# Loading a group's source list ahead of its edge attributes in a two-layer graph network

## The chip, the cores and the metric

The kernel runs on one core of one Trainium2 chip. The metric is device time in microseconds (us): the median of three runs, 1938.66 us before the change (1938.27 to 1946.21). TensorE (PE), VectorE (DVE), ScalarE (ACT) and GpSimd (POOL) compute or gather; SyncE (SP) only issues plain DMAs in this part of the program.

## The reference

Two message-passing layers over 2,500 nodes with 256 features and 80,000 edges that are sorted by their target node. Each layer is followed by a residual and a layer norm. The change touches the second layer alone:

```python
ei = jnp.concatenate([x[src], edge_attr], axis=-1)      # 80000 x (256 + 64)
core = jnp.maximum(ei @ W1 + b1, 0.0) @ W2 + b2
gate = jax.nn.sigmoid(ei @ Wg + bg)
msg = gate * core
agg = jax.ops.segment_sum(msg, dst, num_segments=x.shape[0])
out = agg + x                                           # then layer norm, gamma, beta
```

## The kernel before, in words

The first layer writes, for every node, a row of `node_table`: x1 @ [W1 | Wg] of its 256 features, with the biases. The second layer therefore gathers a finished 512-wide row for each edge instead of x[src], and only the product with the 64 edge attributes is left to be added.

Edges are cut into 125 groups of 5 tiles of 128 edges (640 edges). Two tiles make a chunk, so a group is two and a half chunks. Four groups make a quad (10 chunks): after each quad PE adds its messages by target node (line 791) and VectorE waits for that. All engines run the same list of ticks, one per chunk, each with its own fixed lead or lag. There is no scheduler: each engine's order is the order of the code, and semaphores tie them together.

For group g the kernel does this, with the lines of the profile:

- SP loads the transposed edge attributes twice, into partitions 0 to 63 and 64 to 127 of `edge_f` (line 359: two DMAs of 160 KB), and the 640 source indices into `src_slot` (line 364: 2.5 KB). Both buffers have two slots, so group g writes where group g-2 was.
- POOL reads `src_slot` and issues five gathers from `node_table` into `rows` (line 429), one per tile. `rows` has ten slots, so a gather of group g waits until VectorE has made the messages of the tiles two groups back (`msg_ready`).
- ACT copies `edge_f` into `edge_r` (line 558, `split_hi`). It waits for `edge_in`, which both halves of the edge load raise. In ACT's order this copy stands three ticks ahead of the group's first chunk, behind lines 592 (`h_hi`), 601 (sigmoid) and 606 (bias) of that tick.
- VectorE subtracts, so that the lower half of `edge_r` holds the rounding rest (line 1134, `split_lo`, two instructions, each raising `edge_split` by one). It stands behind line 1206 (`h_lo`), which needs ACT's `h_hi` of the same tick.
- PE multiplies `edge_r` by the edge weights (lines 819, 824, 825, `edge_products`), one tick ahead of the chunk; at a group's first chunk it waits for both `edge_split`. Ahead of it in PE's order stands `turn_rows` (line 836), which waits for the gathered rows; behind it `second_product` (lines 850 to 852), then the sums.

SP's order decides when the loads of group g leave:

```python
if not (static(g) and g < 2):
    sp.wait_ge(edge_split, 2 * (g - 1))
# two edge loads
if not (static(g) and g < 2):
    for j in range(GROUP):
        sp.wait_ge(row_in[q * GROUP + j], 16 * i)
# load of the source list
```

`edge_split` at 2(g-1) says that VectorE is through with the edge attributes of group g-2. `row_in` at 16i says that all five gathers of group g-2 have landed, so that its indices are no longer needed. During the first 80 groups of this loop SP also loads one tile of nodes (`f_x`, then `f_xb`, 125 KB) after each odd group, for the end of the kernel. One DMA queue carries all that SP issues; the gathers of POOL use another, on the same 16 DMA engines.

In the text below S(g) is the issue of group g's source list and E(g) that of its two edge loads.

Of the kernel before, what the change touches and what calls it, by code (L numbers as in the profile page):

```python
# [13 lines left out]
GROUP = 5  # L14
# [12 lines left out]
def build(nc, x, xT, src, dst, etype, edge_T, basis, comp, loop_w, bias0,  # L27
# [26 lines left out]
    with ctx:  # L54
        def sb(name, shape, dt=F32):
            return ctx.enter_context(nc.sbuf_tensor(name, shape, dt))

        def sem(name):
            return ctx.enter_context(nc.semaphore(name))
# [11 lines left out]
        src_slot = sb("src_slot", [P, RING0, GROUP], I32)  # L71
# [101 lines left out]
        src1_in = [sem(f"src1_in{q}") for q in range(2)]  # L173
        edge_in = [sem(f"edge_in{q}") for q in range(2)]
        edge_hi, edge_split = sem("edge_hi"), sem("edge_split")
        row_in = [sem(f"row_in{q}") for q in range(2 * GROUP)]
# [17 lines left out]
        def static(v):  # L194
            return isinstance(v, int)

        def rounds(eng, ring, step):


            for q in range(ring):  # L200
                step(q, q, 0)
            with eng.Fori(1, G // ring) as i:
                for q in range(ring):
                    step(q, ring * i + q, i)
            for q in range(G % ring):
                step(q, G - G % ring + q, G // ring)
# [45 lines left out]
        def in_batch(b):  # L252
            return slice(BATCH * b, BATCH * (b + 1))
# [78 lines left out]
        def nodes(n):  # L332
            return bass.ds(n * NODE_TILE, NODE_TILE)
# [4 lines left out]
        @block.sync  # L338
        def _(sp):
            sp.dma_start(dst_i[:, :], dst).then_inc(edges_in, 16)  # L340
            sp.dma_start(typ_i[:, :], etype).then_inc(edges_in, 16)
            sp.dma_start(comp_bc[:, :],
                         comp.rearrange("(o r) b -> o (r b)", o=1).to_broadcast([P, NR * NB])).then_inc(edges_in, 16)

            def load_src0(q, g, i):
                if not (static(g) and g < RING0):
                    sp.wait_ge(x_in[q], 16 * GROUP * i)
                sp.dma_start(src_slot[:, q, :], src[g, :, :]).then_inc(src0_in[q], 16)

            rounds(sp, RING0, load_src0)  # L350

            sp.wait_ge(layer0_summed, 1)
            sp.wait_ge(staged, NT)

            def load_edges(q, g, i):
                if not (static(g) and g < 2):
                    sp.wait_ge(edge_split, 2 * (g - 1))
                for half in range(2):
                    sp.dma_start(edge_f[half * DE:(half + 1) * DE, q, :],
                                 edge_T[:, bass.ds(g * GE, GE)]).then_inc(edge_in[q], 16)  # L360
                if not (static(g) and g < 2):
                    for j in range(GROUP):
                        sp.wait_ge(row_in[q * GROUP + j], 16 * i)
                sp.dma_start(src_slot[:, q, :], src[g, :, :]).then_inc(src1_in[q], 16)

            def by_tile(rows_dram):
                return rows_dram.rearrange("(n p) d -> p n d", p=NODE_TILE)

            def load_nodes(to, rows_dram, n, landed):
                sp.dma_start(to[0:NODE_TILE, bass.ds(n, 1), :].rearrange("p o d -> p (o d)"),  # L370
                             rows_dram[nodes(n), :]).then_inc(landed, 16)

            for q in range(2):
                load_edges(q, q, 0)
            sp.wait_ge(x1_out, 16 * NT)
            sp.wait_ge(xb_out, 16 * NT)
            with sp.Fori(1, NT + 1) as i:
                for q in range(2):
                    load_edges(q, 2 * i + q, i)
                load_nodes(f_x, x1_dram, i - 1, x1_in)  # L380
            with sp.Fori(NT + 1, 2 * NT + 1) as i:
                for q in range(2):
                    load_edges(q, 2 * i + q, i)
                load_nodes(f_xb, xb_dram, i - (NT + 1), xb_in)
            with sp.Fori(2 * NT + 1, PAIRS) as i:
                for q in range(2):
                    load_edges(q, 2 * i + q, i)
            load_edges(0, G - 1, PAIRS)

            for b in range(BATCHES):  # L390
                sp.wait_ge(out_by_act, BATCH // 2 * (b + 1))
                sp.wait_ge(out_by_pool, BATCH // 2 * (b + 1))
                sp.dma_start(by_tile(out)[:, in_batch(b), :], f_x[0:NODE_TILE, in_batch(b), :]).then_inc(out_done, 16)
            sp.wait_ge(out_done, 16 * BATCHES)
# [916 lines left out]
```

## Time and profile before

| What | Value |
|---|---|
| Median of three runs | 1938.66 us (1938.27 to 1946.21) |
| The profiled execution | 1938.66 us, of it span of the trace 1936.7 us |
| PE busy | 1554.5 us, 80% of the span |
| POOL busy | 1232.1 us, 64% |
| VectorE busy | 1145.5 us, 59% |
| ACT busy | 698.0 us, 36% |
| Gathers of layer 2 (line 429) | 625, issue to landing 5.5 us |
| Edge loads (line 359) | 250, issue to landing 4.8 us |

The second layer runs from about 838 us to 1880 us of the span. A shape like 128x512 is partitions by elements. An idle time is shown in square brackets behind an instruction, with what ended it. Of two edge loads that SP issues together the timeline shows one row, marked x2.

### The profile page before, as it was taken

The numbers are of one execution on the slowest core, as the hardware profiler recorded it, in microseconds if no ns is written. First come the engines' busy times: TensorE is split into PE (matmuls) and PEld (weight loads), VectorE is DVE, ScalarE is ACT, GpSimd is POOL, SyncE is SP. The second block draws the span as 40 slices with busy tenths as digits, with TensorE's granted clock in tenths as the row PEclk, the third lists the DMA queues.
The fourth block names the chain that finished last, engine by engine and source line by source line (L and its number), as shares of the span: only waits on it lengthen the run. The fifth ranks groups of instructions, "written<-read, shape, count | busy, mean of one in ns | idle before, by whom it ended". The sixth has DMA issues, their size and how long they took to land.

```text
span 1936.7 us, 38206 instructions
## 1 busy us (share of the span) xinstructions
PE 1554.5 (80%) x12004; PEld 1419.8 (73%) x12004; DVE 1145.5 (59%) x2456; ACT 698.0 (36%) x1213; POOL 1232.1 (64%) x1272
## 2 busy tenths in 40 slices
PE   4666577667686667779999999999999999999980
PEld 3655566556576556668888988988888888888970
DVE  5344344344434444347777767677777777777766
ACT  3000000000000000035565656565556566665653
POOL 7777777777777777645565555555555555555533
PEclk8888797898778888789999999999999999999995
DMA  5344444344344444358777777777777777776731
GB/s 162 103 123 117 112 125 123 107 121 124 107 123 120 117 116 123 107 165 219 201 207 203 213 206 208 208 207 205 202 208 206 204 200 203 200 207 196 209 93 53
DMA packets 160649, 312.37 MB, mean 161 GB/s; under 512 B 66382, under 2 KB 81827, under 8 KB 160583
## 3 DMA queue, kind: packets, MB, share of 16 engines
q0 software_dynamic: 80000, 245.84, 44.3%
q1 hardware_dynamic: 64157, 49.97, 10.4%
q10 hardware_dynamic: 16426, 15.82, 2.8%
q8 instruction: 24, 0.39, 0.1%
q14 instruction: 42, 0.34, 0.1%
HBM read 298.71 MB, written 12.80 MB: 161 GB/s over the span
## 4 chain that ended last, share of the span: by engine, by line
POOL 30%; PE 30%; issue 18%; DVE 11%; DMA 7%; DVEq 3%; POOLq 0%; ACT 0%; SPq 0%; ACTq 0%
POOL x_rows L411 28%; PE bank L819 5%; DMA rows<-node_table,src_slot 5%; PE bank L852 4%; PE bank L850 4%; PE bank L851 4%; PE bank L791 4%; PE bank L836 3%; DVE h_lo L1206 3%; DVEq L974 3%; DVE edge_r L1134 2%; PE bank L824 2%; PE bank L825 2%; POOL rows L429 2%; DVE msg L1191 1%
## 5 line engine op out<-in xcount | busy, mean ns | idle before, releaser
L429 POOL DMA_INDIRECT rows<-node_table,src_slot x625 | 591.9, 947 | 456.9 <-issue 205.5
L411 POOL DMA_INDIRECT x_rows<-in_x,src_slot x625 | 617.3, 988 | 193.2 <-issue 188.0
L722 PE MATMUL bank<-whot,x_rows 128*128 128x128 f32 x2500 | 409.5, 336 | 254.5 <-DMA x_rows<-in_x,src_slot 233.8
L722 PEld LDWEIGHTS bank<-whot,x_rows 128*128 128x128 f32 x2500 | 388.3, 246 | 294.5 <-issue 188.9
L852 PE MATMUL bank<-w_hi,h_lo 128*128 128x256 f32 x1250 | 348.8, 279 | 0.0
L850 PE MATMUL bank<-w_hi,h_hi 128*128 128x256 f32 x1250 | 347.6, 278 | 0.2 <-ACT bank L606 0.2
L851 PE MATMUL bank<-w_lo,h_hi 128*128 128x256 f32 x1250 | 347.5, 278 | 0.0
L1191 DVE TENSOR_TENSOR msg<-rows,bank 128x512 f32<-128x512 f32 x313 | 214.4, 685 | 196.7 <-PE bank L791 103.8
L592 ACT ACTIVATE h_hi<-bank 128x512 fp32r<-128x512 f32 x313 | 185.8, 594 | 225.2 <-PE bank L836 223.0
L601 ACT ACTIVATE rows<-rows 128x512 f32<-128x512 f32 x313 | 197.7, 632 | 190.3 <-DVE rows L1203 189.7
L1023 DVE TENSOR_TENSOR sumT<-sumT,bank 128x256 f32 x125 | 52.7, 422 | 351.0 <-PE bank L722 335.6
L1203 DVE TENSOR_TENSOR rows<-bank,rows 128x512 f32<-128x512 f32 x313 | 214.0, 684 | 65.2 <-PE bank L825 31.0
L851 PEld LDWEIGHTS bank<-w_lo,h_hi 128*128 128x128 f32 x1250 | 234.8, 188 | 0.0
L850 PEld LDWEIGHTS bank<-w_hi,h_hi 128*128 128x128 f32 x1250 | 234.5, 188 | 0.4 <-issue 0.4
L852 PEld LDWEIGHTS bank<-w_hi,h_lo 128*128 128x128 f32 x1250 | 234.7, 188 | 0.0
L819 PE MATMUL bank<-edge_r,we_hi 128*128 128x256 f32 x626 | 188.9, 323 | 51.9 <-DVE edge_r L1134 51.9
L1206 DVE SCALAR_TENSOR_TENSOR h_lo<-bank,h_hi 128x512 fp32r<-128x512 f32 x313 | 212.7, 680 | 3.6 <-ACT h_hi L592 3.4
L836 PE MATMUL bank<-ident,rows 128*128 128x128 f32 x1250 | 195.2, 276 | 11.6 <-DMA rows<-node_table,src_slot 11.3
L606 ACT ACTIVATE bank<-b_bc 128x512 f32<-128x512 f32 x313 | 182.7, 584 | 0.0
L819 PEld LDWEIGHTS bank<-edge_r,we_hi 128*128 128x128 f32 x626 | 118.8, 190 | 66.2 <-issue 55.7
L836 PEld LDWEIGHTS bank<-ident,rows 128*128 128x128 f32 x1250 | 142.7, 141 | 30.3 <-DMA rows<-node_table,src_slot 17.0
L819 PE MATMUL bank<-edge_r,we_lo 128*128 128x256 f32 x626 | 162.6, 282 | 0.0
(98 smaller groups left out, 1861.3 us busy)
## 6 DMA issues: line engine op xcount, KB each, us to landing
edge_f<-in_edge_T SPq DMA_DIRECT2D x250, 160.0 KB, 4.8
x_rows<-in_x,src_slot POOLq DMA_INDIRECT x625, 2.8
rows<-node_table,src_slot POOLq DMA_INDIRECT x625, 5.5
node_table<-table_s ACTq DMA_DIRECT2D x20, 250.0 KB
src_slot<-in_src SPq DMA_DIRECT2D x250, 2.5 KB, 1.8
xT_s<-in_xT ACTq DMA_DIRECT2D x20, 125.0 KB
x_rows<-x_s ACTq DMA_DIRECT2D x20, 125.0 KB
x_beta_rows<-xb_s ACTq DMA_DIRECT2D x20, 125.0 KB
```

What stands on the lines that cost most here:

```text
L411: pool.indirect_dma_start(out=x_rows[:, q * GROUP + j, :], out_offset=None, in_=x, in_offset=bass.IndirectOffsetOnAxis(ap=src_slot[:, q, j ...
L429: pool.indirect_dma_start(out=rows[:, ten, :], out_offset=None, in_=h_table, in_offset=bass.IndirectOffsetOnAxis(ap=src_slot[:, q, j:j + 1 ...
L601: act.activation(gates, gates, ACT.Sigmoid).then_inc(gate_ready, 1)
L722: last = pe.matmul(bank[5 + slot][:, c * NB * WIN:(c + 1) * NB * WIN], x_rows[:, q * GROUP + j, c * P:(c + 1) * P], whot[:, slot, j, :, :] ...
L819: pe.matmul(bank[ten % 2][:, c * 2 * P:(c * 2 + width) * P], part[:, c * P:(c + 1) * P], edges, start=(c == 0 and part is we_hi), stop=Fal ...
L836: last = pe.matmul(bank[ten % 2][:, to:to + P], rows[:, at + j, c * P:(c + 1) * P], ident[:, :], is_transpose=True, start=False, stop=(j = ...
L850: pe.matmul(to, hi, w2_hi[:, c, :], start=False, stop=False, skip_group_check=True)
L851: pe.matmul(to, hi, w2_lo[:, c, :], start=False, stop=False, skip_group_check=True)
L852: last = pe.matmul(to, lo, w2_hi[:, c, :], start=False, stop=(c == C - 1), skip_group_check=True)
L1191: dve.tensor_tensor(msg[:, msg_slots(u, ten), :], rows[:, row_slots(u, ten)[1], D:2 * D], by_edge(4, u, ten), ALU.mult).then_inc(msg_ready, 1)
L1203: dve.tensor_tensor(gates, by_edge(2, u, ten), gates, ALU.add).then_inc(pre_ready, 1)
L1206: dve.scalar_tensor_tensor(out=h_lo[:, half, :, 0:wide], in0=pre_turned(u, ten), scalar=0.0, in1=h_hi[:, half, :, 0:wide].bitcast(F32), op ...
```

## The change

The two halves of `load_edges` change places: the wait on the gathered rows and the load of the source list come first, the wait on `edge_split` and the two edge loads second. No DMA, no wait and no other engine's instruction is added or dropped. Line numbers move a little: after the change the source list is loaded at line 359 and the edges at line 363.

```diff
             def load_edges(q, g, i):
                 if not (static(g) and g < 2):
+                    for j in range(GROUP):
+                        sp.wait_ge(row_in[q * GROUP + j], 16 * i)
+                sp.dma_start(src_slot[:, q, :], src[g, :, :]).then_inc(src1_in[q], 16)
+                if not (static(g) and g < 2):
                     sp.wait_ge(edge_split, 2 * (g - 1))
                 for half in range(2):
                     sp.dma_start(edge_f[half * DE:(half + 1) * DE, q, :],
                                  edge_T[:, bass.ds(g * GE, GE)]).then_inc(edge_in[q], 16)
-                if not (static(g) and g < 2):
-                    for j in range(GROUP):
-                        sp.wait_ge(row_in[q * GROUP + j], 16 * i)
-                sp.dma_start(src_slot[:, q, :], src[g, :, :]).then_inc(src1_in[q], 16)
```

The body of SP's first loop of the second layer (one even and one odd group, then a tile of nodes; here `x_rows` is the DRAM tensor of layer 1's result), before:

```order
L359 ISA [waits edge_split]
L359 DMA edge_f<-in_edge_T 64x640 x2
L363 REGISTER_ALU
L364 DMA src_slot<-in_src 128x5 [waits row_in3,row_in2,row_in4,row_in1,row_in0]
L357 REGISTER_ALU
L359 ISA [waits edge_split]
L359 DMA edge_f<-in_edge_T 64x640 x2
L364 DMA src_slot<-in_src 128x5 [waits row_in8,row_in7,row_in9,row_in6,row_in5]
L370 ISA
L370 REGISTER_ALU
L370 DMA f_x<-x_rows 125x256
```

The same body after the change:

```order
L359 ISA [waits row_in3,row_in2,row_in4,row_in1,row_in0]
L359 DMA src_slot<-in_src 128x5
L361 ISA
L363 DMA edge_f<-in_edge_T 64x640 [waits edge_split]
L363 DMA edge_f<-in_edge_T 64x640
L359 ISA [waits row_in8,row_in7,row_in9,row_in6,row_in5]
L359 DMA src_slot<-in_src 128x5
L361 REGISTER_ALU
L363 DMA edge_f<-in_edge_T 64x640 [waits edge_split]
L363 DMA edge_f<-in_edge_T 64x640
L370 ISA
L370 REGISTER_ALU
```

Each pair of edge loads now stands behind the `row_in` wait of its own group instead of ahead of it, and the tile of nodes stands behind the odd group's edge loads instead of ahead of the next even group's.

The end of SP's list, the last group (124) and the stores, in one piece of the difference:

```order
-L359 DMA edge_f<-in_edge_T 64x640 [waits edge_split]
-L359 DMA edge_f<-in_edge_T 64x640
-L364 DMA src_slot<-in_src 128x5 [waits row_in3,row_in2,row_in4,row_in1,row_in0]
+L359 DMA src_slot<-in_src 128x5 [waits row_in3,row_in2,row_in4,row_in1,row_in0]
+L363 DMA edge_f<-in_edge_T 64x640 [waits edge_split]
+L363 DMA edge_f<-in_edge_T 64x640
```

The same three instructions stand there in the new order; what follows them on SP is unchanged.

## Rows read from the trace of the kernel before

**Rows 1.** Windows: length, each engine's busy us, PEclk, DMA share, GB/s; layer 2's middle.

```profile
870.00:1226.00 356.00, 336.46 (x3063) 316.07 (x3062) 261.23 (x496) 213.75 (x379) 204.85 (x216) 1.00 0.75 208
```

**Rows 2.** Waits, 860 to 1900 us: total us, times, longest.

```profile
POOL rows L429 <- DVE msg L1191: 200.7, 102, 4.4
PE bank L819 <- DVE edge_r L1134: 48.7, 30, 1.8
POOL rows L429 <- DMA src_slot<-in_src: 21.5, 29, 3.1
```

**Rows 3.** Waits of SP's own queue, same stretch.

```profile
SPq L363 <- DMA rows<-node_table,src_slot: 610.4, 241, 5.6
SPq L359 <- DVE edge_r L1134: 92.7, 79, 3.3
```

**Rows 4.** Timeline of SP, groups 59 to 63: start us, length us, instruction.

```profile
1316.30 0.34 SPq L364 DMA_DIRECT2D src_slot<-in_src  x1
...
1320.15 1.14 SPq L359 DMA_DIRECT2D edge_f<-in_edge_T  x2
1326.45 0.34 SPq L364 DMA_DIRECT2D src_slot<-in_src  x1
1327.58 1.14 SPq L359 DMA_DIRECT2D edge_f<-in_edge_T  x2
1334.26 0.34 SPq L364 DMA_DIRECT2D src_slot<-in_src  x1
...
1336.07 1.14 SPq L359 DMA_DIRECT2D edge_f<-in_edge_T  x2
1343.05 0.34 SPq L364 DMA_DIRECT2D src_slot<-in_src  x1
1343.78 1.14 SPq L359 DMA_DIRECT2D edge_f<-in_edge_T  x2
```

**Rows 5.** Timeline of ACT: its copies for groups 59 to 62, one line 592.

```profile
1323.34 0.72 ACT L558 ACTIVATE edge_r<-edge_f 128x640 fp32r<-128x640 f32 x1
...
1332.72 0.72 ACT L558 ACTIVATE edge_r<-edge_f 128x640 fp32r<-128x640 f32 x1
...
1338.30 0.72 ACT L558 ACTIVATE edge_r<-edge_f 128x640 fp32r<-128x640 f32 x1
1339.28 0.60 ACT L592 ACTIVATE h_hi<-bank 128x512 fp32r<-128x512 f32 x1 [0.26 <-PE bank L836]
...
1349.23 0.72 ACT L558 ACTIVATE edge_r<-edge_f 128x640 fp32r<-128x640 f32 x1
```

**Rows 6.** Edge loads, whole span, from the view of line 359.

```profile
DMA to landing us min/median/max: 3.0/4.8/6.5
```

**Rows 7.** Windows, columns as in rows 1: two short stretches of group 61.

```profile
1327.00:1331.40 4.40, 3.76 (x32) 3.79 (x33) 3.69 (x8) 2.26 (x5) 1.88 (x3) 1.00 0.65 191
1334.90:1340.40 5.50, 5.50 (x48) 5.37 (x47) 4.64 (x10) 3.84 (x8) 3.52 (x5) 1.00 0.87 229
```

**Rows 8.** Timeline of VectorE, the tick in which group 61's edges are split.

```profile
1340.04 0.68 DVE L1206 SCALAR_TENSOR_TENSOR h_lo<-bank,h_hi 128x512 fp32r<-128x512 f32 x1
1340.75 0.90 DVE L1134 TENSOR_TENSOR edge_r<-edge_f,edge_r 64x320 fp32r<-64x320 f32 x2
```

**Rows 9.** Timeline of PE: the first edge product of group 61.

```profile
1341.89 0.36 PE L819 MATMUL bank<-edge_r,we_hi 128*128 128x256 f32 x1
```

**Rows 10.** Timeline of all engines, group 57: source list, ACT's copy, PE's edge product.

```profile
1301.08 0.34 SPq L364 DMA_DIRECT2D src_slot<-in_src  x1
...
1305.13 0.72 ACT L558 ACTIVATE edge_r<-edge_f 128x640 fp32r<-128x640 f32 x1
...
1309.29 0.36 PE L819 MATMUL bank<-edge_r,we_hi 128*128 128x256 f32 x1
```

**Rows 11.** Timeline, group 121, the last of its kind: source list, ACT's copy.

```profile
1826.85 0.34 SPq L364 DMA_DIRECT2D src_slot<-in_src  x1
...
1830.74 0.72 ACT L558 ACTIVATE edge_r<-edge_f 128x640 fp32r<-128x640 f32 x1
```

## The prediction

> **What bounds the kernel now.** I read the windows first: in the middle of layer 2 PE is busy 336.46 of 356 us at a granted clock of 1.00, with DMA engines at 0.75 [rows 1]. So PE is the bound of this layer, and whatever makes PE wait there costs its full length unless another wait shrinks for it. The list of waits comes next: PE's own large wait is 48.7 us in 30 pieces at line 819, the edge product, for VectorE's split of the edge attributes [rows 2]. It says two things. The path edge load, ACT's copy (L558), VectorE's split (L1134), PE's product (L819) already ends on PE's critical path once per quad of four groups, and there are 30 such quads. Then SP's own waits: SP waited 241 times, 610.4 us, for the gathered rows ahead of the source list, and 79 times, 92.7 us, for the split ahead of the edges [rows 3]. So the source list leaves the moment the rows land, and what stands behind that wait is late by it. The edges stand ahead of it now; the change puts them behind.
>
> **The change, step by step.** *The source list.* S(g) waits for the landing of group g-2's rows before and after the change. The wait on the split that is taken from ahead of it was over long before: in the period shown E(60), E(61) and E(62) left at 1320.15, 1327.58 and 1336.07, S(60), S(61) and S(62) 6.3 to 7.0 us later [rows 4]. So S does not move, and I price its gain at nothing; the far bound is the 21.5 us that POOL waited for the list [rows 2].
>
> *The edges.* Before, E(g) leaves 6 to 7 us ahead of S(g). After, it leaves behind S(g). Where nothing else holds it, an edge load starts 0.73 us after the source list ahead of it (1343.05 to 1343.78) [rows 4]; I take 0.7. Its wait on the split of group g-2 is over by then (the same wait lets E(g) go 6 to 7 us ahead of S(g) now), so it turns from a real wait into none. Each E(g) so leaves about 7 us later than now.
>
> *When the edges land.* The two halves are issued within 1.14 us, so the second starts about 0.6 us after the first [rows 4], and an edge load lands 4.8 us after its issue in the median, 3.0 at least and 6.5 at most [rows 6]. From E's start to the landing of both that is 0.6 + 4.8 = 5.4 us, with ends 3.6 and 7.1. With 0.7 in front: S + 6.1 us, ends 4.3 and 7.8. I take the median: the stretch into which E(61) moves (1334.9 to 1340.4) has the DMA engines at 0.87, where it lands today (1327 to 1331.4) they are at 0.65 [rows 7], so the quick end is not the nearer one.
>
> *When ACT needs them.* From S(g) to ACT's copy of group g, by the quad's four kinds: group 59: 1316.30 to 1323.34, 7.0 us; group 60: 1326.45 to 1332.72, 6.3; group 61: 1334.26 to 1338.30, 4.0; group 62: 1343.05 to 1349.23, 6.2 [rows 4, 5]. Against 6.1 three of the four have their edges just in time, by 0.1 to 0.9 us. The kind of group 61 has not: the copy is 2.1 us late. The same distance is 4.05 us at group 57 and 3.89 at group 121, the last of the kind [rows 10, 11]. There are 30 such groups (5, 9, ... 121).
>
> *What the late copy does to PE.* ACT's copy of group 61 would start at 1334.26 + 6.1 = 1340.36 instead of 1338.30. Behind it on ACT stands line 592, which can start after the copy's 0.72 us, at 1341.08 instead of 1339.28, and ends 0.60 later at 1341.68 [rows 5]; lines 601 and 606 of the same tick follow it. VectorE's line 1206 needs that result and started at 1340.04; it moves to 1341.68. The split starts 0.71 behind it and takes 0.90, so it ends at 1343.29 instead of 1341.65 [rows 8]. PE's edge product started 0.24 after the split's end, at 1341.89 [rows 9]; it moves to 1343.53, 1.6 us later. With the same steps at group 57: 1301.08 + 6.1 + 0.72 + 0.60 + 0.71 + 0.90 + 0.24 = 1310.35, where it started at 1309.29: 1.1 us later, because other work held PE there for longer [rows 10]. I take 1.5 us, nearer to group 61.
>
> *Does PE get it back?* Behind the product on PE come the second product and the sums of the quad. VectorE's messages wait for those, POOL's gathers wait for the messages (102 times, 200.7 us [rows 2]), and the next S of this kind waits for those rows. So the next quad's S, edges and copy all move with PE, and the same 1.5 us comes again. Nor does PE's wait of 30 times 1.6 us shrink: it comes after the sums, from VectorE's work that starts when they end. What is in danger beside it is small: groups 59, 60 and 62 have 0.1 to 0.9 us in hand, and behind a quad's late copy the engines that need them are later too.
>
> *The node tiles.* In the first 80 groups the 125 KB tile now leaves behind the odd group's edges instead of ahead of the next even group's. Nothing waits for it before the end; I price it at nothing.
>
> *The sum.* 30 times 1.5 us = 45 us. The profiled execution took 1938.66 us, the same as the median of the runs (span 1936.7, so 2 us lie around it): 1938.66 + 45 = 1983.7. With the quick end of the landing the copy is 0.3 us late; the room between copy and product at group 61 (1.6 late of 2.1) takes 0.4, and the sum is nothing: 1938.7. With the slow end the copy is 3.8 us late and PE 3.3: 30 times that is 99 us, 2038.
>
> **A rule against the slow landing.** The rows show 4.8 us for half of a group's edges in the median [rows 6]. The Trainium skill, page "DMA: Bandwidth & Descriptors", section "Anatomy of one DMA", prices a GpSimd-issued transfer at about 2.0 us plus its bytes at 436 GB/s; for both halves (327,680 bytes) that would be 2.75 us, an estimate from that page. By it the edges would be there 3.5 us after S and nothing would be late. The trace's shortest half took 3.0 us and the median one 4.8, so I go by the trace and keep the rule as the second rival.
>
> **The rivals.**
> *Faster: the list arrives earlier.* Mechanism: POOL's wait for the list at line 429 goes, as the list is no longer queued behind 320 KB of edges. Price: at most 21.5 us [rows 2], so 1917 us. It decides only if S leaves or lands earlier and the edges are not late. Against it: S leaves on the rows' landing in 241 cases [rows 3], and 6 us after the edges, which have landed by then. Chance 0.04.
> *No change: the edges land in time.* If a half lands in about 3.3 us as where DMA engines have room [rows 6, 7], the copy is at most 0.6 us late, and ACT and PE have 0.4 us of room: 0 to 6 us, 1939 to 1945. For it speaks the 3.0 at the short end; against it the 0.87 DMA share of the stretch. The same time would come if PE's delay were taken from its later wait of 48.7 us. By the rule of the Trainium skill above this is the result: 1938.7. Chance 0.12.
> *Slower still: the edges land late in every group.* If edges and gathers delay each other to the 6.5 us end, the copy of the group-61 kind is 3.2 to 3.8 us late (both halves 6.5 to 7.1 us behind E's start), and those of groups 60 and 62 by 1.5 as well: 80 to 99 us, 2019 to 2038. Rows 6 has such landings, though not as the median. Chance 0.12.
>
> **How the numbers follow.** The forecast, PE 0.7 to 2.3 us later per quad (halves landing in 4.0 to 5.6 us), has 0.72: 1960 to 2008 us, with 1984 as its middle. The time is that of this case. The 8-in-10 range takes in the top of the second rival and the beginning of the third: 1945 to 2014. About 0.5% (10 us) is what a measurement here can tell from no change. Faster by more than that: 0.04 (first rival). Within it: 0.12 (second). Slower: 0.72 + 0.12 = 0.84.
>
> **What would show it.** Right: each edge load on SP starts 0.6 to 0.8 us behind its source list; SP no longer waits for VectorE; in 30 groups ACT's copy waits about 2 us for the edges' DMA; PE's wait at line 819 grows from 30 to about 60 pieces, by some 45 us; a quad takes about 34.4 us instead of 32.9 (S(57) to S(121), 525.8 us for 16 quads [rows 10, 11]). Wrong: the copy starts without a wait for the DMA in the kind of group 61 (then the landing was mis-sized); the copy waits but PE's total wait does not grow (then the delay is absorbed); or waits for edges show up in all four kinds. A source list that starts earlier against the rows' landing would show the first rival.

## The result, and the profile after

| | before | after |
|---|---|---|
| Median | 1938.73 us (1938.27 to 1946.21) | 2002.29 us (2000.03 to 2005.49) |
| Ratio | | 1.032, 95% interval 1.029 to 1.035 |
| The profiled execution | 1938.66 us, span 1936.7 | 1991.2 us, span 1988.5 |
| ACT's first copy of edges (L558) | at 837.4 us | at 832.0 us |
| From there to the end | 1099.3 us | 1156.5 us |

The change makes the kernel slower by 63.6 us; 1984 was forecast, with a range to 2014. The profiled execution is 11 us quicker than the median of the timed ones, so the bookkeeping below is done on it: 52.5 us slower, in which layer 1, which the change does not touch, was 5.4 us shorter and layer 2 took 57.2 us more (0.7 us lie around the span).

The list of waits, 860 to 1960 us, of the changed kernel (total us, times, longest; it answers to [rows 2]):

```profile
PE bank L819 <- DVE edge_r L1134: 89.3, 61, 3.3
...
ACT edge_r L558 <- DMA edge_f<-in_edge_T: 69.7, 30, 3.5
DVE h_lo L1206 <- ACT h_hi L592: 57.0, 31, 3.2
```

A wait that was not there before has come: 30 times ACT waits for the edges, 2.3 us each. It is handed on 31 times to VectorE, and PE's wait at the edge product has twice as many pieces and 40.6 us more. SP's own waits, same stretch, against [rows 3]:

```profile
SPq L358 <- DMA rows<-node_table,src_slot: 766.2, 242, 7.0
...
SPq L363 <- DVE edge_r L1134: 8.9, 20, 0.8
```

SP still waits for the gathered rows ahead of the source list, and hardly for the split. One quad shows it in time. SP, ACT, VectorE and PE around group 61 (start us, length us, instruction; the rows answer to [rows 4, 5, 8, 9]):

```profile
1357.48 0.34 SPq L359 DMA_DIRECT2D src_slot<-in_src  x1
1358.00 1.14 SPq L363 DMA_DIRECT2D edge_f<-in_edge_T  x2
...
1363.96 0.74 ACT L558 ACTIVATE edge_r<-edge_f 128x640 fp32r<-128x640 f32 x1 [2.48 <-DMA edge_f<-in_edge_T]
1364.61 0.58 ACT L592 ACTIVATE h_hi<-bank 128x512 fp32r<-128x512 f32 x1
...
1365.22 0.69 DVE L1206 SCALAR_TENSOR_TENSOR h_lo<-bank,h_hi 128x512 fp32r<-128x512 f32 x1 [1.98 <-ACT h_hi L592]
1365.94 0.89 DVE L1134 TENSOR_TENSOR edge_r<-edge_f,edge_r 64x320 fp32r<-64x320 f32 x2
...
1359.24 0.35 PE L819 MATMUL bank<-edge_r,we_hi 128*128 128x256 f32 x1
...
1367.08 0.36 PE L819 MATMUL bank<-edge_r,we_hi 128*128 128x256 f32 x1 [1.02 <-DVE edge_r L1134]
1378.00 0.36 PE L819 MATMUL bank<-edge_r,we_hi 128*128 128x256 f32 x1
```

Edges leave 0.52 us behind the list, ACT has its copy 6.48 us behind the list instead of 4.04, and every step behind the copy (592, 1206, the split, the product) follows without a gap: 3.12 us from copy to product. The three products of PE are those of groups 60, 61 and 62.

From the starts of PE's first edge product in each group the quad can be cut into four steps. The table gives their means over 28 quads (groups 8 to 119), the falls of the granted clock in layer 2 from group 4 on (counted in the trace's record of the clock), and ACT's waits for edges, for the kernels that move loads:

| kernel | 60 to 61 | 61 to 62 | 62 to 63 | 63 to 64 | falls | ACT waits for edges | median us |
|---|---|---|---|---|---|---|---|
| before | 6.03 | 10.97 | 7.42 | 8.52 | 0 | none listed | 1938.73 |
| after | 7.65 | 11.15 | 7.42 | 8.53 | 4 | 69.7 us in 30 | 2002.29 |
| after, again | 7.73 | 11.41 | 7.42 | 8.54 | 9 | 76.7 us in 33 | 2002.41 |
| new order, odd groups | 7.64 | 11.32 | 7.42 | 8.54 | 6 | 68.8 us in 31 | 1997.22 |
| new order, even groups | 5.75 | 10.96 | 7.42 | 8.52 | 0 | 0.4 us in 1 | 1931.47 |
| both waits, edges, list | 7.32 | 10.99 | 7.40 | 8.53 | 2 | 58.8 us in 32 | 1977.82 |
| after, half of the bytes | 6.98 | 11.03 | 7.43 | 8.53 | 1 | 49.3 us in 31 | 1966.38 |
| edges behind three rows | 5.76 | 10.94 | 7.43 | 8.59 | 0 | none listed | 1932.22 |

The loss sits in one of four steps, 1.62 us of it, the step that ends at group 61's product; two others are the same to 0.01 us. The step behind it grows by 0.18 us in the mean, for another reason, the clock: where no fall lies in it, it takes 10.98 us after the change and 10.96 before.

### The profile page after: what moved, and what is told of

Same layout as the page of the kernel before. It is cut to its first block, busy times and chain, and to the rows that moved or that the text cites. A ratio compares the mean times of both kernels' runs of the same rounds, so it can differ in the third digit from the quotient of the medians.

```text
span 1988.5 us, 38206 instructions
## 1 busy us (share of the span) xinstructions
PE 1567.2 (79%) x12004; PEld 1427.1 (72%) x12004; DVE 1147.5 (58%) x2456; ACT 692.3 (35%) x1213; POOL 1228.4 (62%) x1272
## 4 chain that ended last, share of the span: by engine, by line
POOL 28%; PE 22%; issue 19%; DVE 14%; DMA 11%; DVEq 4%; ACT 1%; SPq 1%; POOLq 1%; ACTq 0%
POOL x_rows L411 27%; DMA edge_f<-in_edge_T 5%; DMA rows<-node_table,src_slot 4%; DVE edge_r L1134 4%; PE bank L791 4%; DVE h_lo L1206 4%; PE bank L819 3%; DVEq L974 3%; PE bank L852 3%; PE bank L850 3%; PE bank L851 2%; DVE msg L1191 2%; PE bank L836 2%; PE bank L722 1%; DVE rows L1203 1%
## 5 line engine op out<-in xcount | busy, mean ns | idle before, releaser
L836 PEld LDWEIGHTS bank<-ident,rows 128*128 128x128 f32 x1250 | 142.9, 141 | 34.1 <-DMA rows<-node_table,src_slot 21.1
```

The lines of the kernel that those rows point to most:

```text
L836: last = pe.matmul(bank[ten % 2][:, to:to + P], rows[:, at + j, c * P:(c + 1) * P], ident[:, :], is_transpose=True, start=False, stop=(j = ...
```

## Experiments

The theory (late copy): edges that leave behind the landing of group g-2's rows come too late for ACT's copy in one kind of group out of four (5, 9, ... 121), and that alone delays PE. Rivals: edges and gathers crowd each other everywhere; the small packets of the list in front hold the edges up; the order of SP's waits costs in itself.

**The changed kernel again.**

> The changed kernel once more, to see what a second trace of it shows. Theory (late copy): ACT's copy (L558) of the groups 5, 9, ... 121 waits about 2.3 us for the edges in 30 groups, and that alone makes each quad of four groups 1.6 to 1.9 us longer: 1991 to 2005 us. The first trace gave 52 us of loss, the timed runs 61: the rest would be falls of the granted clock to half (four of them in the first trace, 1.5 us each) and the length of layer 1 (832 us there, 837 before), so this trace should show layer 2 from ACT's first copy to the end at 1150 to 1165 us, against 1099 before. Rival (crowding: edges and gathers delay each other everywhere): waits for edges or rows that are longer in all four kinds of group, not in one.

Measured: 2002.41 us, ratio 1.0328 (1.0300 to 1.0356). From ACT's first copy (at 839.9 us) to the end it took 1169.1 us in this trace, more than the 1150 to 1165 expected. ACT waits in 33 groups: the 30 of group 61's kind, two at the start of layer 2, and group 24. The step to group 61 is nearly that of the first trace (7.73 and 7.65); what differs most is the clock, nine falls instead of four. What a fall costs is shown by two equal stretches, from group 53's and from group 57's product to the next group's. Windows of the changed kernel's first trace (length, busy us and instructions of each engine, PEclk, DMA share, GB/s):

```profile
1332.30:1343.20 10.90, 10.86 (x113) 9.65 (x114) 6.75 (x13) 5.39 (x10) 4.96 (x6) 1.00 0.61 161
1296.40:1308.90 12.50, 12.43 (x114) 10.79 (x115) 6.83 (x13) 5.40 (x10) 5.01 (x6) 0.86 0.51 148
```

The same work takes 1.6 us more where the granted clock is 0.86 in the mean instead of 1.00, that is, where it was at the lower of its two levels for a part of the stretch. PE's timeline of the same trace, at the beginning of the two stretches, shows that here PE had waited longer ahead of the fall:

```profile
1296.47 0.36 PE L819 MATMUL bank<-edge_r,we_hi 128*128 128x256 f32 x1 [1.52 <-DVE edge_r L1134]
...
1332.34 0.36 PE L819 MATMUL bank<-edge_r,we_hi 128*128 128x256 f32 x1 [0.88 <-DVE edge_r L1134]
```

Falls came in every profiled execution with the late copy (1 to 9, 31 in all) and in none without it. The length of one wait does not decide: at group 109 of the first trace (1783.20) PE waited 2.21 us for the split, and the granted clock stayed at 1.00. Nor is it a wait for the split each time: ahead of two falls of the kernel with the new order for odd groups, and of both falls of the kernel with both waits first (the two kernels that follow), PE had waited 1.8 to 3.4 us for gathered rows. The step from 61 to 62 with a fall in it takes 1.5 us more in the mean of the traces (1.4 to 1.7 in single ones).

**The new order for odd groups alone, and for even groups alone.** `rows`, `list` and `edges` stand for the three parts of `load_edges`:

```diff
+                if q == 1:      # odd groups; the other kernel: q == 0
+                    wait_rows(); load_list(); load_edge_attr()
+                else:
+                    load_edge_attr(); wait_rows(); load_list()
```

> The new order for odd groups alone; even groups load edges first, as before. Theory (late copy): the kind that is late (5, 9, ... 121) is odd, so the whole loss stays: 45 to 65 us, 1984 to 2004 us, with ACT's copy waiting for edges in 30 groups. Rival (crowding): half of the edge loads are back in their places, so about half of the loss: 1965 to 1975 us.

> The new order for even groups alone; odd groups load edges first, as before. Theory (late copy): the even kinds have their edges in time and the odd ones leave early again: 1933 to 1946 us, no change from before, and ACT's copy waits for no edges. Rival (crowding): half of the loads are moved, so about half of the loss: 1965 to 1975 us.

Measured: odd alone 1997.22 us, ratio 1.0302 (1.0277 to 1.0328); even alone 1931.47 us, ratio 0.9968 (0.9952 to 0.9984). Half of the moved loads carry the whole loss, and it is the half with group 61's kind in it; crowding as the cause, which would have split the loss, falls. Loads and gathers do hold each other up with the odd groups' loads moved: PE's waits for gathered rows at line 836 are 34.1 us in 38 there, against 5.7 in 10 before. But in 28 of the 30 late groups the product still starts within 0.3 us of the split's end, so it is the late copy that ends last. The new order for even groups is even 6 us quicker than before. In its trace PE's waits at line 836 for gathered rows are 1.7 us and, of its weight loads, 2.3; in the kernel before they were 5.7 and 10.1:

```profile
PEld bank L852 <- DMA rows<-node_table,src_slot: 2.3, 3, 1.5
PE bank L852 <- DMA rows<-node_table,src_slot: 1.7, 2, 1.3
```

(Line 836 is line 852 there.) That group 62's edges no longer run beside the gathers that group 61's tick needs fits this, but was not tested by itself.

**Both waits first, then edges, then the list.**

```diff
+                if late and q == 1:
+                    sp.wait_ge(edge_split, 2 * (g - 1))
+                wait_rows()
+                if late and q == 0:
+                    sp.wait_ge(edge_split, 2 * (g - 1))
+                load_edge_attr()
+                load_list()
```

> Both waits first, then the two edge loads, then the source list: edges are behind the wait for the gathered rows as after the change, but not behind the list. Theory (late copy): edges leave 0.55 us earlier than after the change, so the copy of groups 5, 9, ... is late by 0.55 less and a quad loses about 1.1 to 1.3 us: 30 to 42 us of loss, 1969 to 1981 us. Rival (the list in front is what costs, its small packets holding up the edges behind it): the loss goes almost whole: 1939 to 1950 us.

Measured: 1977.82 us, ratio 1.0208 (1.0175 to 1.0241), 40 us of loss. SP and ACT of this kernel at group 61 (line 571 is line 558 there):

```profile
1355.37 1.15 SPq L368 DMA_DIRECT2D edge_f<-in_edge_T  x2
1356.61 0.54 SPq L364 DMA_DIRECT2D src_slot<-in_src  x1
...
1361.30 0.74 ACT L571 ACTIVATE edge_r<-edge_f 128x640 fp32r<-128x640 f32 x1 [1.79 <-DMA edge_f<-in_edge_T]
```

The copy still waits, 5.93 us behind the edges' start. Most of the loss is there without the list in front, so it is the wait that costs, not the list in front. This order has a price of its own, as the list now leaves 1.2 us behind the edges: POOL waits 141.6 us for it, in 72 pieces, against 18.1 after the change. It does not change the reading, as in 28 of the 30 late groups PE's product starts within 0.3 us of the split's end. Over the quads the copy comes 5.79 us (median) behind the edges' start, against 0.53 + 5.54 = 6.07 behind the list after the change: 0.28 us earlier, and the step to group 61 is 0.33 us shorter. With two falls of the clock instead of four to nine that makes the 24 us to the changed kernel only in part (30 times 0.33 is 10, the falls 3 to 11); the rest was not traced.

**Half of the bytes.**

```diff
+                    wide = 8 if late and half == 1 else GE
-                    sp.dma_start(edge_f[half * DE:(half + 1) * DE, q, :],
-                                 edge_T[:, bass.ds(g * GE, GE)]).then_inc(edge_in[q], 16)
+                    sp.dma_start(edge_f[half * DE:(half + 1) * DE, q, 0:wide],
+                                 edge_T[:, bass.ds(g * GE, wide)]).then_inc(edge_in[q], 16)
```

> The order after the change, but from group 2 on the second edge load moves only 8 of its 640 columns (the lower half of the edge buffer keeps old values, so the rounding rest of the edge attributes is left out); every wait and the number of loads stay. Theory (late copy): what matters is when the edges land; with half of the bytes they land 0.8 to 1.5 us sooner, the copy of groups 5, 9, ... is 0.5 to 1.3 us late instead of 2.1 and a quad loses 0 to 0.7 us: 1937 to 1958 us. Rival (the order of the waits and issues on SP costs, not the transfer): 1995 to 2005 us, as after the change.

Measured: 1966.38 us, ratio 1.0141 (1.0105 to 1.0176): between the two sides, 8 us above the theory's upper end and 29 below the rival. SP and ACT of this kernel at group 61 (lines 371 and 570 are 363 and 558 of the changed kernel):

```profile
1348.05 1.14 SPq L371 DMA_DIRECT2D edge_f<-in_edge_T  x2
...
1352.75 0.74 ACT L570 ACTIVATE edge_r<-edge_f 128x640 fp32r<-128x640 f32 x1 [1.30 <-DMA edge_f<-in_edge_T]
```

From the edges' start to the copy it takes 4.91 us in the median instead of 5.54: half of the bytes took only 0.63 us away, not 0.8 to 1.5. The step to group 61 is shorter by 0.67 us. So the step follows the landing one for one (as much sooner as the edges land, as much sooner PE goes on), and my size for the bytes was wrong. The trace's records of DMA packets show why: the first load still moves all its 160 KB. In the late kind the first packet of the edges starts 1.6 us behind the issue in both kernels, and the last one ends at 4.7 us after the change and at 3.9 us here (medians), right behind the first load's own last packet, at 3.7. About 3 us of the 5.54 are thus the transfer of both halves beside the gathers; the other 2.5 lie ahead of it and behind it and do not shrink with the bytes. Of the 36 us between this kernel and the changed one 30 times 0.67 makes 20, and one fall of the clock instead of four to nine 5 to 12; the rest was not traced.

**Edges behind three of the five rows.** As above, with `wait_rows(0, 3)` ahead of the edges and the rest ahead of the list.

> Edges leave behind the landing of the first three of the five gathers of group g-2, the source list behind all five. Theory (late copy): two gathers are 2.5 us, so edges leave about 2.5 us before those of the run with both waits first, the copy of groups 5, 9, ... is on time: 1930 to 1946 us. Rival (any edge load behind a wait for gathered rows crowds the gathers): 1955 to 1975 us.

Measured: 1932.22 us, ratio 0.9963 (0.9946 to 0.9979). The loss is gone and the 6 us of the even-groups kernel are there again. The edges of group 61's kind left 5.56 us ahead of the list (median), 4.3 us earlier than with both waits first (1.23) and not 2.5, because the last two gathers of those rows are issued late: in the period of group 61 POOL waits 2.2 us for messages ahead of them. Here an edge load behind a wait for gathered rows costs nothing, as it leaves that much earlier.

**VectorE's split ahead of lines 1203 and 1206**, in the kernel before and in the changed one:

```diff
+                    if at := group_at(k, i, -2, 0):
+                        split_lo(at[0], at[1] % 2, 0)
+                        split_lo(at[0], at[1] % 2, 1)
                     if at := chunk_at(k, i, 0):
...
                                                  op1=ALU.subtract).then_inc(lo_ready, 1)
-                    if at := group_at(k, i, -2, 0):
-                        split_lo(at[0], at[1] % 2, 0)
-                        split_lo(at[0], at[1] % 2, 1)
```

> The kernel before, with VectorE's two split instructions ahead of line 1203 and line 1206 of the same tick instead of behind them. Theory (the path copy, split, edge product ends on PE in the fourth kind of each quad, 48.7 us in 30 waits): the split comes up to 1.3 us sooner there, so PE's wait at the edge product shrinks to 0 to 15 us: 1895 to 1920 us. Rival (the delayed line 1206 takes its place: the second product waits 0.9 us more in every group): 1938 to 1965 us.

> The changed kernel, with VectorE's two split instructions ahead of lines 1203 and 1206 of the same tick. Theory (late copy, reaching PE through lines 592 and 1206 and the split behind them): the split no longer waits for line 592 and line 1206, so a copy that is 2.1 us late reaches PE 0.3 to 0.6 us late instead of 1.6, and the wait of the fourth kind shrinks too: 1900 to 1950 us. Rival (the late copy holds ACT, and the second product waits for ACT's h_hi whatever the split does): 1985 to 2000 us.

Measured: 1932.73 us, ratio 0.9975 (0.9955 to 0.9996), and 1986.40 us, ratio 1.0234 (1.0206 to 1.0263). Both times the rival came nearer. In the changed kernel with the split first, VectorE and PE at group 61 read (line 1209 is line 1206 there):

```profile
1363.14 0.89 DVE L1134 TENSOR_TENSOR edge_r<-edge_f,edge_r 64x320 fp32r<-64x320 f32 x2 [1.73 <-ACT edge_r L558]
1364.07 0.69 DVE L1206 TENSOR_TENSOR rows<-bank,rows 128x512 f32<-128x512 f32 x1
1364.67 0.68 DVE L1209 SCALAR_TENSOR_TENSOR h_lo<-bank,h_hi 128x512 fp32r<-128x512 f32 x1
...
1365.41 0.38 PE L819 MATMUL bank<-edge_r,we_hi 128*128 128x256 f32 x1 [1.63 <-DVE h_lo L1209]
```

The split is through at 1364.03, and PE starts 1.4 us later, behind line 1209: the edge product also waits for the `h_lo` of two chunks earlier (lines 811 and 812, since both use the same bank). VectorE does its list one by one and the late copy stands at its head, so it is 3.04 us from copy to product in this order and 3.11 in the other (medians). In the kernel before with the split first, the list of waits shows that PE's 48.7 us were for the most part not removed but changed their name:

```profile
PE bank L819 <- DVE h_lo L1209: 39.3, 30, 1.4
```

**A version that beats both.** If `h_lo` and the split must both be early in the fourth kind of a quad, what stands ahead of both has to go. In the kernel before VectorE sat idle there; its list of waits and its timeline at group 59:

```profile
DVE rows L1203 <- issue: 24.2, 25, 1.0
```

```profile
1325.19 0.69 DVE L1203 TENSOR_TENSOR rows<-bank,rows 128x512 f32<-128x512 f32 x1 [1.00 <-issue]
```

It is the time of the register loads that fetch the windows' places (`base_of`). They were moved behind line 1206 and the split, with the new order for even groups alone; a second kernel also put the split first:

```diff
-                    added = [(at[0], four, base_of(QUAD * at[0] + four)) for lag in (6, 5)
...
                         split_lo(at[0], at[1] % 2, 1)
+                    added = [(at[0], four, base_of(QUAD * at[0] + four)) for lag in (6, 5)
...
```

> A version meant to beat both: the new order for even groups alone, and VectorE's register loads of the windows' places (about 1.0 us in the fourth kind of each quad, idle ahead of line 1203 in the kernel before) moved behind line 1206 and the split of the same tick. Theory (PE's wait of 1.6 us in the fourth kind ends on VectorE's list): 1203, 1206 and the split come about 1.0 us sooner, PE's wait shrinks by 0.8 to 1.0 in 30 quads: 1900 to 1912 us. Rival (the register loads only move their time to the messages and gathers behind them): 1926 to 1938 us.

> As the run with the register loads moved, and the two split instructions ahead of lines 1203 and 1206. Theory: PE's edge product in the fourth kind waits for both the split and line 1206, whichever is later; the order of the two gains 0.3 us more per quad at most: 1893 to 1912 us. Rival (line 1206 is the one that ends last): the same as the run with the register loads alone, or up to 10 us slower.

Measured: 1900.50 us, ratio 0.9793 (0.9774 to 0.9813), and 1900.49 us, ratio 0.9800 (0.9781 to 0.9818). The first one's waits (lines 835 and 1150 are 819 and 1134 there):

```profile
DVE hot L997 <- issue: 24.3, 30, 0.9
...
PE bank L835 <- DVE edge_r L1150: 15.3, 30, 0.6
...
ACT edge_r L574 <- DMA edge_f<-in_edge_T: 9.1, 12, 2.5
```

VectorE's idle time has moved behind the split, to the next line of its list (997, which is 981 before); PE's wait is 0.5 us in each quad instead of 1.6, and the kernel is 39.5 us quicker than before, 6 us of it from the order of the loads (the even-groups kernel). The split's place adds nothing. Twelve waits of ACT for the edges are back, all in even groups: with shorter quads their edges have become the tight ones.

## Why the prediction came out as it did

- *The list does not move, the edges move behind it:* as put. The edges follow by 0.53 to 0.55 us in the median, 0.7 was taken.
- *Landing:* S + 6.1 us was taken and 6.08 is the median of the copies of group 61's kind (0.53 to the issue, 5.54 to the copy). The parts were off in opposite directions by about 0.15 us, and that the sum came out to 0.02 us is luck. The wide ends, 4.3 and 7.8, were not needed: the copies in question lay between 5.6 and 7.3.
- *Which groups are late:* one kind of four. The waits for edges number 30, and the odd/even pair of kernels put the loss there.
- *From copy to PE:* 3.17 us was added up from rows and 3.11 measured; 1.5 us per quad was forecast, chosen between 1.1 and 1.6, and 1.62 measured. The step named the split as what PE waits for; with the split first, `h_lo` held PE for as long. The size of the delay was right because `h_lo` was on the same list, but the reading that PE's path runs over the split alone was too narrow: it made the forecasts for the two split-first kernels miss.
- *Does PE get it back?* No, as put: the steps from 62 to 63 and 63 to 64 are unchanged.
- *The sum* is the step that was too small: 45 us against 57.2 in layer 2 of the first trace, and 63.6 between the medians. 30 times 1.62 is 48.6; four falls of the clock at 1.5 us make 6; some 2.6 us are left, about 1.5 of them at the start of layer 2, where the pipeline fills (from ACT's first copy to that of group 8 it took 65.6 us before and 70.2 after, with one fall and one of the 30 late copies among them). The clock had been taken as it stood, at 1.00 [rows 1]; that a wait of PE would also cost clock was not in the sum. The second trace, with nine falls, had 69.8 us more in layer 2: 30 times 1.70 is 51, the falls 13.5, and 5 are not traced.
- *Between the profile and the timed runs* of the changed kernel 11 us remain. The two traces show falls of the clock (4 and 9) and layer 1 (832.0 and 839.9 us) differing by that much from one execution to the next; which of the two made the timed runs slower was not seen.
- *The rivals.* The list brought next to nothing: POOL's wait for it went from 21.5 to 18.1 us, and 3.4 us is all there is of the first rival. The edges in time did not come about, nor did edges late in every group. For the second rival the prediction took its estimate of 2.75 us for a group's edges from the price of a GpSimd-issued transfer in the Trainium skill, page "DMA: Bandwidth & Descriptors", section "Anatomy of one DMA". The trace does not agree for SP's loads that run beside the gathers: 5.54 us from issue to copy, and still 4.91 with half of the bytes. By the packets, about 3 us of the 5.54 are the transfer of both halves beside the gathers and 2.5 lie around it. By that page of the Trainium skill 0.75 us would be an estimate for the bytes of both, beside its fixed 2.0.

## What to carry to other kernels

When two loads on one queue change places, compare for each the distance from its new issue to its first use with its landing time, separately for every phase of the period: three kinds of group had 6.2 to 7.0 us and lost nothing, the fourth had 4.0 and cost 1.6 us each time. A load that needs a late wait belongs behind one that can go early; move the phases apart, as they can differ in sign: here the even groups gained 6 us and the odd ones lost 60. And a wait on the bounding engine may be named after one producer while another, next on the same engine's list, is as late: shorten what stands ahead of both, as the move of the register loads did here.

## What the runs showed of the hardware

- The granted clock of TensorE fell to its lower level in every run in which PE waited for the late edges (1, 2, 4, 6, 9 and 9 times in layer 2 from group 4 on) and in none of the other six; a fall cost about 1.5 us of a quad of 35 (1.6 in the stretches of 10.9 and 12.5 us above). A delay of PE can so cost more than its length. Which wait brings a fall and which does not was not found out.
- Two edge loads of 160 KB each took 5.54 us from issue to use beside the gathers, and 4.91 us with half of the bytes. Half of the bytes did not save a copy that was 2.3 us late in the mean; moving the issue some 4 us forward did.
